# Mixture-of-experts kernel on one core: the first expert tile is built from two units and started around the last routing

## The chip, the core and the metric

One core of a Trainium2 chip. The engines that matter here are PE (TensorE, matrix products and transposes), DVE (VectorE), ACT (ScalarE), POOL (GpSimd, which also issues the scattering DMAs) and SP (SyncE, which issues most loads). Each runs its own program in order and waits on semaphores. The metric is the device time of one execution in microseconds.

## What is computed

Four sequences of 256 tokens of width 128 pass through a gated block of three dense layers, then through a top-2-of-8 mixture of experts. Cut to what matters:

```python
# block 1, per sequence b, x of (256, 128)
s0, s1 = relu(x @ swi[0]) @ swo[0], relu(x @ swi[1]) @ swo[1]
eo = relu(x @ wi[label[b]]) @ wo[label[b]]
w = softmax(relu(concat(eo[0], s0[0], s1[0]) @ g1) @ g2)      # from the first token alone
X = eo * w[0] + s0 * w[1] + s1 * w[2]
# block 2, over all 1024 tokens
topv, topi = top_k(X @ Wg + bg, 2)
p = softmax(topv)
out = X
for e in range(8):
    h = silu(X * p @ W1[e]) * (X * p @ W3[e])                 # for the pairs that chose e
    out = out + (h @ W2[e] where topi == e)
return x + out
```

## The kernel before

**Units.** Block 1 runs sequence by sequence; a sequence is a unit `u`, from 0 to 3. On PE, `up` makes the hidden layer in pieces, `down(u, q, h)` multiplies source `q` (two shared ones and CHOSEN) for the token half `h`, four products of two passes each. Only half 0 is needed for the gate (`gate_hidden`, `gate_logits` on PE; `gate_input`, `gate_spread`, `gate_max`, `gate_weights` on DVE; an Exp on ACT). DVE then mixes the three sources with `combine` into `yT`, PE's `route` gives logits and token rows, DVE's `choose` picks two experts per token, ACT and DVE make the pair weights, PE's `ranks` and DVE's `slots` give each pair its row in the DRAM table `slot_rows`. POOL's `scatter(u)` writes the rows, four indirect DMAs a unit.

**Expert tiles.** Each expert has its own region of `slot_rows`. Tiles of 128 pairs of one expert are read back by SP (`load_tile`), transposed on PE (`transpose_x`), split into a high and a low part by ACT (`slot_x_hi`) and DVE (`slot_x_lo`), multiplied by W1 and W3 (`slot_up`, three passes each), gated by `silu` on ACT and `gated_hidden` on DVE, transposed again (`transpose_h`) and multiplied by W2 (`slot_down`). The first four tiles (HEAD) are written out; the rest run in a loop of six tiles and a tail. 20 tiles are used in the runs here.

**Two tables.** Which expert and which rows a tile has stands in `tile_exp` and `tile_row`, worked out on DVE by chains of tiny operations. The first five tiles (EARLY) are full after three units, so their table is made during unit 3 (`early_experts`, `early_rows`). The other 18 entries (LATE) need the last unit's counts: `early_used`, `late_count`, `late_past`, `late_experts`, `late_rows`, interleaved with the DVE steps of tiles 0 to 2. The semaphore `s_tab` counts the parts: 1 and 2 for the early table, 3 and 4 for `late_experts`, 5 for `late_rows`. PE reads `tile_exp` into a register ahead of each tile (`expert_of`), and ahead of step 3 also the number of tiles (`count_used`), for which it waits until `s_tab` is 4. SP waits for 5, reads the row of tile 5, then the count, then loads the tile.

**Padding.** What an expert's region has behind its last row is filled by `pad_slots`: SP for six experts, ACT for two, one behind its step 0 and one behind its step 1. Each takes a register read and a DMA of 66 KB, and all wait for `padding_rows` on DVE. Tiles from number 5 on wait until the padding has landed.

**Order.** Everything is in hand-written order. After unit 3's products PE does `warm(20)` (products with no use), the transposes of tiles 0 and 1, `route(3)`, `slot_up(0)`, `ranks(3)`, `totals`, and the steps.

Of the kernel before, what the change touches and what calls it, by code (L numbers as in the profile page):

```python
# [14 lines left out]
P = 128  # L15
# [4 lines left out]
def adaln_ffn_kernel(nc, x, labels, cond_wi, cond_wo, swi, swo, g1, g2, Wg, bg, W1, W2, W3, out):  # L20
# [24 lines left out]
    SLOT_ROWS = E * REGION + P  # L45
# [4 lines left out]
    EARLY = -(-((T - S) * TOPK - E * (P - 1)) // P)  # L50
    LATE = TILES - EARLY
# [20 lines left out]
    with ExitStack() as ctx:  # L72
# [26 lines left out]
        total_ps = [small[0:1, 64:64 + E], banks[1][0:1, 0:E]]  # L99
# [40 lines left out]
        denom = sb("denom", [P, TPB])  # L140
        chosen = sb("chosen", [P, NT, TOPK, E], BF16)
# [27 lines left out]
        tl_late = sb("tl_late", [1, LATE])  # L169
        tile_row = sb("tile_row", [1, TILES], I32)  # L170
# [24 lines left out]
        s_rows_out = [sem(f"rows_scattered{i}") for i in range(2)]  # L195
# [27 lines left out]
        s_pno = sem("pair_numbers_copied")  # L223
        s_tab, s_padrow = sem("tile_table_ready"), sem("padding_rows_ready")
# [4 lines left out]
        def f32(ap):  # L229
            return ap.bitcast(F32)  # L230

        def count_used(eng):

            eng.wait_ge(s_tab, 3)
            return eng.value_load(tiles_used[0:1, 0:1], min_val=ALWAYS, max_val=TILES)
# [5 lines left out]
        SP_PADS = 6  # L241
# [11 lines left out]
        def _(sp):  # L253
# [42 lines left out]
            sp.dma_start(slot_rows[E * REGION:, :], pad[:, :]).then_inc(s_fill, 16)  # L296
# [24 lines left out]
            used = count_used(sp)  # L321
            sp.wait_ge(s_fill, 16 * (E + 1))
            sp.wait_ge(s_rows_out[1], 16 * TOPK * TPB)
            for j in range(EARLY, STEPS):
                load_tile(0, j, late_row if j == EARLY else None)
            with sp.Fori(1, TILES // STEPS) as n:
                for i in range(STEPS):
                    load_tile(n, i)
# [29 lines left out]
        def _(pool):  # L358
# [29 lines left out]
            pool.memset(tl_ahead[:, 0:1], 0.0).then_inc(s_const, 1)  # L388

# [10 lines left out]

            def scatter(u):
                pool.wait_ge(s_row, 2 * (u + 1))
                pool.wait_ge(s_pw, u + 1)
                pool.wait_ge(s_slot, u + 1)
                for r in range(TOPK * TPB * u, TOPK * TPB * (u + 1)):
                    pool.indirect_dma_start(slot_rows[:, :], bass.IndirectOffsetOnAxis(slot_u[:, r:r + 1], 0),  # L406
                                            rows[:, r, :], None).then_inc(s_rows_out[u == NU - 1], 16)
# [25 lines left out]
            lo_parts(7)  # L433
            add_base(0, NT - TPB)
            scatter(3)
# [20 lines left out]
        def _(act):  # L456
# [62 lines left out]
            for u in range(1, NU):  # L519
# [22 lines left out]
                gate_exp_of(u)  # L542
# [54 lines left out]
        def _(dve):  # L597
# [43 lines left out]

            def combine(u):
# [12 lines left out]
                ins.then_inc(s_yT, 1)  # L655

# [44 lines left out]
            def past_experts(tiles, n):  # L701

                link(V.tensor_tensor(tl_pre[:, :, :], upto[:, :, :], tiles[:, :].unsqueeze(1).to_broadcast([1, E, E]), ALU.mult))
                link(V.tensor_reduce(tl_cum[:, :], tl_pre[:, :, :], AX_X, ALU.add))
                link(V.tensor_tensor(tl_past[:, 0:n, :], tl_cum[:, :].unsqueeze(1).to_broadcast([1, n, E]),
# [476 lines left out]
```

## Time and profile before

| | us |
|---|---|
| median of 3 runs (133.49 to 134.27) | 133.9 |
| the profiled execution, its own time | 132.68 |
| its span, first to last instruction | 130.8 |
| PE busy | 112.1 (86%) |
| DVE / ACT / POOL busy | 60.3 / 65.7 / 55.9 |

The span has four parts: block 1 until about 54 us, the routing of the last unit until about 59 us, the expert tiles until about 118 us, and the reading back and summing of the pairs. All places below are microseconds from the start of the span. A row of the timeline gives the start, the duration, the engine, the line and the tiles; in square brackets stands how long the engine had been idle and what ended that.

### The profile page before, as it was taken

Reading aid. Unit: us, or ns where it says so; the run is one execution under the profiler, and the core shown is the slowest. Engines: PE = TensorE matmul, PEld = TensorE weight load, DVE = VectorE, ACT = ScalarE, POOL = GpSimd, SP = SyncE. Lnnn points to the kernel's source line nnn. Section 1 sums busy time; section 2 is a strip of 40 time slices with the busy share of each in tenths; the row PEclk is TensorE's granted clock in tenths of the full one; section 3 lists DMA queues with packets and bytes.
Section 4 is the critical chain, followed back from the end, with each engine's and each line's share of the span. In section 5 each row is a group of like instructions: output and inputs, shape, how many; then the busy total and the mean of one; then the engine's idle time right before and its main releaser. Section 6 shows DMA issues by size and latency. Waiting matters only on the chain.

```text
span 130.8 us, 2992 instructions
## 1 busy us (share of the span) xinstructions
PE 112.1 (86%) x854; PEld 101.6 (78%) x855; DVE 60.3 (46%) x221; ACT 65.7 (50%) x139; POOL 55.9 (43%) x71
## 2 busy tenths in 40 slices
PE   6898999999999899888985999999999999991000
PEld 6798999999999799766873998888999888890000
DVE  0500367525755634676980555333345543440063
ACT  3584578867845840177532654564556445530000
POOL 6230740389178758905833333332443333446000
PEclk9999999999999999999999999999999999999555
DMA  4999999999302001222422222111112000001373
GB/s 88 311 283 334 368 363 379 382 316 298 106 21 66 1 21 57 62 55 70 116 81 65 67 63 60 27 29 23 41 39 56 32 20 25 20 23 45 93 279 122
DMA packets 18434, 16.04 MB, mean 123 GB/s; under 512 B 2272, under 2 KB 14565, under 8 KB 18418
## 3 DMA queue, kind: packets, MB, share of 16 engines
q1 hardware_dynamic: 16976, 13.57, 34.1%
q0 software_dynamic: 1152, 2.13, 5.1%
q8 instruction: 9, 0.15, 0.4%
q10 hardware_dynamic: 290, 0.14, 0.4%
q14 instruction: 7, 0.06, 0.2%
HBM read 12.57 MB, written 3.52 MB: 123 GB/s over the span
## 4 chain that ended last, share of the span: by engine, by line
PE 61%; DMA 13%; DVE 10%; issue 5%; ACT 4%; POOL 3%; SPq 2%; POOLq 0%
PE cond_out L951 12%; PE bank L1072 6%; PE small L1081 5%; PE bank L1081 5%; PE cond_out L895 5%; PE cond_out L893 5%; PE cond_out L894 5%; PE bank L893 4%; DMA wi_raw<-slot_rows 3%; DMA wi_raw<-pair_out 3%; PE bank L894 3%; PE bank L895 3%; DMA wi_raw<-in_L_cond_swi 3%; POOL slot_rows L406 2%; DMA slot_rows<-rows,slot_u 2%
## 5 line engine op out<-in xcount | busy, mean ns | idle before, releaser
L441 POOL DMA_INDIRECT pair_out<-y_sb,pair_no x20 | 19.7, 983 | 35.2 <-DVE y_sb L825 32.8
L951 PE MATMUL cond_out<-h_sb,wo_sb 128*128 128x128 f32 x192 | 24.6, 279 | 0.3 <-ACT h_sb L481 0.3
L406 POOL DMA_INDIRECT slot_rows<-rows,slot_u x16 | 16.2, 1011 | 19.5 <-DVE slot_u L698 15.9
L951 PEld LDWEIGHTS cond_out<-h_sb,wo_sb 128*128 128x128 f32 x192 | 22.7, 192 | 0.7 <-issue 0.5
L549 ACT ACTIVATE h_sb<-cond_out,wi_raw 128x512 f32<-128x512 f32 x20 | 13.7, 686 | 18.1 <-PE cond_out L895 18.1
L893 PE MATMUL cond_out<-w_hi,slot_xlo 128*128 x40 | 17.5, 437 | 0.0
L811 DVE TENSOR_TENSOR slot_xlo<-tokens_ps,slot_xhi 128x128 fp32r<-128x128 f32 x18 | 5.2, 289 | 24.3 <-ACT slot_xhi L545 24.3
L481 ACT ACTIVATE h_sb<-bank 128x512 f32<-128x512 f32 x22 | 13.0, 598 | 6.0 <-PE bank L895 5.3
L895 PE MATMUL cond_out<-w_hi,slot_xhi 128*128 x40 | 15.8, 396 | 0.0
L894 PE MATMUL cond_out<-w_lo,slot_xhi 128*128 x40 | 15.7, 391 | 0.0
L817 DVE SCALAR_TENSOR_TENSOR h_sb<-cond_out,wi_raw,h_sb 128x512 f32<-128x512 f32 x20 | 14.8, 740 | 0.0
L553 ACT ACTIVATE h_sb<-bank 128x512 f32<-128x512 f32 x20 | 11.9, 597 | 5.1 <-PE bank L1072 5.0
L893 PE MATMUL bank<-xT_hi,wi_lo 128*128 128x256 f32 x44 | 13.5, 308 | 0.8 <-DVE wi_lo L615 0.7
L1072 PE MATMUL bank<-wg_ident,h_sb 128*128 128x128 f32 x80 | 12.2, 274 | 0.4 <-issue 0.4
L894 PE MATMUL bank<-xT_lo,wi_hi 128*128 128x256 f32 x44 | 12.4, 282 | 0.0
L895 PE MATMUL bank<-xT_hi,wi_hi 128*128 128x256 f32 x44 | 12.4, 282 | 0.0
L1072 PEld LDWEIGHTS bank<-wg_ident,h_sb 128*128 128x128 f32 x80 | 9.2, 141 | 2.3 <-DVE h_sb L817 0.8
L1081 PE MATMUL small<-w_sb,h_sb 128*128 x80 | 10.7, 276 | 0.0
L1081 PE MATMUL bank<-w_sb,h_sb 128*128 x80 | 10.6, 275 | 0.0
L1081 PEld LDWEIGHTS small<-w_sb,h_sb 128*128 128x128 f32 x80 | 9.7, 192 | 0.1
L1081 PEld LDWEIGHTS bank<-w_sb,h_sb 128*128 128x128 f32 x80 | 9.7, 192 | 0.0
L415 POOL TENSOR_TENSOR w_lo<-w_raw,w_hi 128x1024 fp32r<-128x1024 f32 x4 | 9.5, 2368 | 0.1
(129 smaller groups left out, 180.0 us busy)
## 6 DMA issues: line engine op xcount, KB each, us to landing
w_raw<-in_L_ffn_W SPq DMA_DIRECT2D x16, 256.0 KB, 4.9
w_sb<-in_L_ffn_W SPq DMA_DIRECT2D x8, 256.0 KB, 5.8
wi_raw<-slot_rows SPq DMA_DIRECT2D x20, 66.0 KB, 1.9
wi_raw<-in_L_cond_wi SPq DMA_DIRECT2D x4, 256.0 KB, 4.5
wo_sb<-in_L_cond_wo SPq DMA_DIRECT2D x4, 256.0 KB, 5.7
wi_raw<-pair_out SPq DMA_DIRECT2D x4, 256.0 KB, 3.9
wi_raw<-in_L_cond_swi SPq DMA_DIRECT2D x2, 256.0 KB, 3.5
wo_sb<-in_L_cond_swo SPq DMA_DIRECT2D x2, 256.0 KB, 4.2
```

Of the source, the lines that this page charges most:

```text
L406: pool.indirect_dma_start(slot_rows[:, :], bass.IndirectOffsetOnAxis(slot_u[:, r:r + 1], 0), rows[:, r, :], None).then_inc(s_rows_out[u == ...
L441: pool.indirect_dma_start(pair_out[:, :], bass.IndirectOffsetOnAxis(pair_no[:, j % STEPS:j % STEPS + 1], 0), y_sb[:, j % OUTS, :], None, b ...
L481: A(h_sb[:, q, p * KP * S:(p + 1) * KP * S], hidden_bank(g)[:, :], ACT.Relu).then_inc(s_relu, 1)
L549: A(act1[:, p, :], u1_ps[p], ACT.Silu, scale=slot_x[:, i, D + 1:D + 2]).then_inc(s_silu, 1)
L553: A(hidT[:, p, :], hT_ps[:, :], ACT.Copy).then_inc(s_hTc, 1)
L817: V.scalar_tensor_tensor(hid[:, p, :], u3_ps[p], slot_x[:, i, D + 1:D + 2], act1[:, p, :], ALU.mult, ALU.mult).then_inc(s_mul, 1)
L893: mm(o, lhs[1], rhs[0], start=start, stop=False)
L894: mm(o, lhs[0], rhs[1], start=False, stop=False)
L895: return mm(o, lhs[0], rhs[0], start=False, stop=stop)
L951: ins = mm(o, wo_sb[:, wi_of(u, q), k, :], h_sb[:, q, k * S + h * P:k * S + (h + 1) * P], start=(k == 0), stop=(k == KC - 1))
L1072: ins = tr(hT_ps[:, k * P:(k + 1) * P], hid[:, p, k * P:(k + 1) * P], ident[:, :])
L1081: ins = mm(y_ps[p][:, 0:D], hidT[:, p, k * P:(k + 1) * P], w, start=(k == 0), stop=(k == KC - 1))
```

## The change

Tile 0 is now taken from the first expert that has 128 pairs after two units. `first_full`, `first_past`, `first_table` (DVE, during units 2 and 3) give its expert and row; SP loads it once the first two units' rows have landed. The early table then covers tiles 1 to 4 (NEXT) and leaves tile 0 out (`tl_first`). The semaphore counts move: `s_tab` is 1 and 2 for tile 0, 3 and 4 for the early table, 5 for the rows of the late table, 6 and 7 for the number of tiles and the late experts.

On PE the second half of unit 3's `down` comes behind the transpose of tile 0; `gate_hidden(3)` and `gate_logits(3)` stand between pieces of it, W1 of tile 0 stands ahead of `route(3)` and W3 behind it; `warm(20)` becomes `warm(10)`, behind tile 1's transpose. On DVE `combine` of unit 3 is done in two halves. The last unit's pair weights no longer come from Exp on ACT and four DVE operations: POOL takes the difference of the top two logits, ACT applies Silu to it, DVE the reciprocal, and POOL multiplies and subtracts. Silu's table is so loaded right behind the last gate's Exp. The late table has its rows first and its experts behind step 2, and each is one operation shorter (a second padding block of 128 rows makes the upper limit on rows needless). ACT's padding of experts 5 and 6 comes ahead of `slot_x_hi(2)`, that of expert 7 behind step 1; SP has five. The low part of expert 7's weights moves from POOL to DVE. Cut to its core:

```diff
@@ SP
-            first_rows = [row_of(j) for j in range(EARLY - 1)]
-            sp.wait_ge(s_rows_out[0], 16 * TOPK * TPB * (NU - 1))
-            for j in range(EARLY):
-                load_tile(0, j, first_rows[j] if j < len(first_rows) else None)
+            r = row_of(0)
+            sp.wait_ge(s_rows_out[0], 16 * TOPK * TPB * (NU - 2))
+            load_tile(0, 0, r)
+            sp.wait_ge(s_tab, 4)
+            next_rows = [row_of(j) for j in range(FIRST, EARLY)]
+            sp.wait_ge(s_rows_out[1], 16 * TOPK * TPB)
+            for j in range(FIRST, EARLY):
+                load_tile(0, j, next_rows[j - FIRST])
             pad_slots(sp, range(SP_PADS))
             sp.wait_ge(s_tab, 5)
             late_row = row_of(EARLY)
-            used = count_used(sp)
@@ ACT
             slot_x_hi(0, 0)
+            gate_exp_of(NU - 1)
+            A(silu_first[:, :], f32(xT_hi[:, 0:1]), ACT.Silu)
+            silu(0, 0, 0)
             slot_x_hi(1, 1)
             rows_of(NU - 1)
-            pair_exp_of(NU - 1)
-            A(gate_sum[:, :], gate_sum[:, :], ACT.Silu)
-            for j in range(HEAD):
+            last_pair_silu()
+            pad_slots(act, range(SP_PADS, E - 1))
+            slot_x_hi(2, 0)
+            for j in range(1, HEAD):
                 step(j, j % 2, j)
-                pad_slots(act, range(SP_PADS + j, E)[:1])
+                if j == 1:
+                    pad_slots(act, range(E - 1, E))
@@ DVE
-            combine(NU - 1)
+            gate_input(NU - 1)
+            early_used()
+            gate_spread(NU - 1)
             slot_x_lo(0, 0)
+            gate_max(NU - 1)
+            gate_weights(NU - 1)
+            combine_half(NU - 1, 0)
+            combine_half(NU - 1, 1)
+            choose(NU - 1)
             slot_x_lo(1, 1)
-            choose(NU - 1)
             count_choices(NU - 1)
-            pair_weights(NU - 1)
+            gap_reciprocal()
             slots(NU - 1)
             padding_rows()
             step(0, 0)
-            early_used()
             late_count()
+            late_cumulated()
             step(0, 1)
-            late_past()
+            late_rows()
+            step(0, 2)
             late_experts()
-            step(0, 2)
-            late_rows()
@@ PE
+            transpose_x(0, 0, 0)
             pe.wait_ge(s_tab, 1)
             expert = {0: expert_of(0)}
-            warm(20)
-            transpose_x(0, 0, 0)
+            down(NU - 1, 0, 1, 0, 2)
+            gate_hidden(NU - 1)
+            down(NU - 1, 0, 1, 2, KC)
+            gate_logits(NU - 1)
+            down(NU - 1, 1, 1)
+            pe.wait_ge(s_tab, 3)
+            expert[1] = expert_of(1)
+            down(NU - 1, CHOSEN, 1)
...
+            slot_up(0, 0, expert[0], U1)
+            route(NU - 1)
+            slot_up(0, 0, expert[0], U3)
             transpose_x(1, 0, 1)
-            route(NU - 1)
...
+            slot_up(1, 1, expert[1], U1)
+            pe.wait_ge(s_row, 2 * NU)
+            transpose_x(2, 0)
+            slot_up(1, 1, expert[1], U3)
-            for j in range(HEAD):
+            for j in range(1, HEAD):
                 if j == HEAD - 1:
-                    pe.wait_ge(s_tab, 4)
+                    pe.wait_ge(s_tab, 7)
                     used = count_used(pe)
```

In ACT's program, from the last gate's Exp on, before (h_sb written at L549 is `silu`, slot_xhi at L545 `slot_x_hi`, TENSOR_LOAD the register read):

```order
L485 ACTIVATE small,gate_sum<-small,gate_nmax 128x3 [waits gate_max_ready]
L545 ACTIVATE slot_xhi<-bank 128x128 [waits slot_x_transposed] x2
L491 ACTIVATE rows<-tokens_ps 128x2x128 [waits logits_ready]
L491 ACTIVATE rows<-tokens_ps 128x2x128
L496 ACTIVATE exp<-top_v 128x1 [waits top_values_ready]
L496 ACTIVATE exp<-top_v 128x1
L568 ACT_TABLE_LOAD
L568 ACTIVATE gate_sum<-gate_sum 128x1
L549 ACTIVATE h_sb<-cond_out,wi_raw 128x512 [waits slot_up1_done]
L545 ACTIVATE slot_xhi<-tokens_ps 128x128 [waits slot_x_transposed]
L247 TENSOR_LOAD pad_row [waits padding_rows_ready]
```

and the same stretch now:

```order
L516 ACTIVATE small,gate_sum<-small,gate_nmax 128x3 [waits gate_max_ready]
L603 ACT_TABLE_LOAD
L603 ACTIVATE silu_first<-xT_hi 128x1
L586 ACTIVATE h_sb<-cond_out,wi_raw 128x512 [waits slot_up1_done]
L582 ACTIVATE slot_xhi<-bank 128x128 [waits slot_x_transposed]
L522 ACTIVATE rows<-tokens_ps 128x2x128 [waits logits_ready]
L522 ACTIVATE rows<-tokens_ps 128x2x128
L578 ACTIVATE exp<-gap 128x2 [waits gap_of_top_two_ready]
L256 TENSOR_LOAD pad_row [waits padding_rows_ready]
```

The table load now stands ahead of the last routing, and the padding's register read, with its DMA and a second such pair, ahead of tile 2's `slot_x_hi` instead of behind it.

In DVE's program, the stretch of the late table before (the rows of L815, L817 and L825 are the steps of the tiles):

```order
L797 TENSOR_REDUCE tl_exp<-tl_past 1x18
L798 TENSOR_SCALAR tile_exp<-tl_exp 1x18 [waits dve_step]
L815 COPY pair_no<-wi_raw 128x1 [waits silu_ready]
L817 SCALAR_TENSOR_TENSOR h_sb<-cond_out,wi_raw,h_sb 128x512 [waits slot_up_done]
L811 TENSOR_TENSOR slot_xlo<-tokens_ps,slot_xhi 128x128 [waits slot_x_hi_ready]
L825 COPY y_sb<-bank 128x128 [waits slot_down_done]
L802 SCALAR_TENSOR_TENSOR tl_skip<-tl_used,tl_all 1x8
L710 TENSOR_TENSOR tl_skips<-tl_past,tl_skip 1x144 [waits dve_step]
L712 TENSOR_REDUCE tl_sum<-tl_skips 1x18 [waits dve_step]
L805 SCALAR_TENSOR_TENSOR tl_row<-tl_sum,tl_late 1x18 [waits dve_step]
L807 TENSOR_SCALAR tile_row<-tl_row 1x18 [waits dve_step]
```

and now:

```order
L900 SCALAR_TENSOR_TENSOR tl_skip<-tl_used,tl_all 1x8 [waits dve_step]
L776 TENSOR_TENSOR tl_skips<-tl_past,tl_skip 1x144 [waits dve_step]
L778 TENSOR_REDUCE tl_sum<-tl_skips 1x18 [waits dve_step]
L903 SCALAR_TENSOR_TENSOR tile_row<-tl_sum,tl_late 1x18 [waits dve_step]
L917 COPY pair_no<-wi_raw 128x1 [waits silu_ready]
L919 SCALAR_TENSOR_TENSOR h_sb<-cond_out,wi_raw,h_sb 128x512 [waits slot_up_done]
L913 TENSOR_TENSOR slot_xlo<-tokens_ps,slot_xhi 128x128 [waits slot_x_hi_ready]
L927 COPY y_sb<-bank 128x128 [waits slot_down_done]
L907 TENSOR_SCALAR tiles_used<-tl_cum 1x1
L909 TENSOR_REDUCE tile_exp<-tl_past 1x18
```

The rows, for which SP waits, are now ahead of the step of tile 2, and the experts, for which PE waits, behind it; before it was the other way round.

## Rows read from the trace of the kernel before

**Rows 1.** Busy time by stretch: from:to, length, busy (instructions) by engine, granted clock

```profile
core 0: us, PE busy (x) PEld busy (x) DVE busy (x) ACT busy (x) POOL busy (x), PEclk, DMA share, GB/s
...
58.60:66.50 7.90, 6.75 (x37) 5.20 (x37) 6.65 (x29) 5.24 (x11) 4.63 (x5) 1.00 0.33 94
...
66.50:71.10 4.60, 2.93 (x19) 2.35 (x19) 1.63 (x6) 1.28 (x2) 2.00 (x2) 1.00 0.19 51
...
71.10:88.40 17.30, 17.28 (x114) 15.06 (x114) 7.82 (x24) 9.36 (x18) 5.16 (x6) 1.00 0.20 53
```

**Rows 2.** Chain that ended last, 53 to 72 us: start, length, engine or DMA

```profile
58.01 1.28 ACT L568
...
67.23 0.27 SPq L304
...
67.79 0.28 SPq L235
...
68.56 2.49 DMA wi_raw<-slot_rows
```

**Rows 3.** Timeline of the last gate and routing: gate, combine, route, choice, padding rows

```profile
51.72 0.29 DVE L631 TENSOR_SCALAR gate_hid<-tokens_ps 128x128 f32<-128x128 f32 x1 [1.28 <-PE tokens_ps L965]
...
52.41 0.30 PEld L972 LDWEIGHTS small<-g_sb,gate_hid 128*128 128x128 f32 x2
...
54.42 1.00 DVE L652 SCALAR_TENSOR_TENSOR yT<-cond_out,gate_w,yT 128x256 f32<-128x256 f32 x2
...
55.96 0.53 PEld L981 LDWEIGHTS tokens_ps<-wg_ident,yT 128*128 128x128 f32 x4
...
57.65 0.19 DVE L674 TENSOR_TENSOR chosen<-small,top_i 128x32 bf16<-128x32 f32 x1
...
58.17 0.15 DVE L685 TENSOR_SCALAR denom<-exp 128x2 f32<-128x2 f32 x1
...
58.81 0.18 DVE L695 TENSOR_TENSOR picked<-chosen,small 128x32 f32<-128x32 bf16 x1
...
59.13 0.14 DVE L783 TENSOR_TENSOR pad_row<-bank,expert_base 1x8 int32<-1x8 f32 x1
```

**Rows 4.** Timeline of DMA issues: a weight load, then the padding on SP and ACT

```profile
15.95 1.51 SPq L273 DMA_DIRECT2D w_raw<-in_L_ffn_W  x1
...
60.01 6.06 SPq L248 DMA_DIRECT2D slot_rows<-pad  x6
...
60.51 0.40 ACTq L248 DMA_DIRECT2D slot_rows<-pad  x1
...
65.74 0.33 SPq L248 DMA_DIRECT2D slot_rows<-pad  x1
```

**Rows 5.** Timeline of DVE from tile 2's slot_x_lo to the end of the late table

```profile
60.84 0.28 DVE L811 TENSOR_TENSOR slot_xlo<-tokens_ps,slot_xhi 128x128 fp32r<-128x128 f32 x1
...
61.04 0.15 DVE L738 TENSOR_SCALAR tl_ahead<-tl_cum 1x8 f32<-1x8 f32 x1
...
61.55 0.21 DVE L786 TENSOR_TENSOR tl_cmp<-bank,full_tiles 1x64 f32<-1x64 f32 x1
...
64.35 0.61 DVE L798 TENSOR_SCALAR tile_exp<-tl_exp 1x18 int32<-1x18 f32 x1
...
64.89 0.13 DVE L815 COPY pair_no<-wi_raw 128x1 uint32<-128x1 uint32 x1
...
66.00 0.14 DVE L802 SCALAR_TENSOR_TENSOR tl_skip<-tl_used,tl_all 1x8 f32<-1x8 f32 x1
...
66.84 0.17 DVE L805 SCALAR_TENSOR_TENSOR tl_row<-tl_sum,tl_late 1x18 f32<-1x18 f32 x1
...
67.04 0.17 DVE L807 TENSOR_SCALAR tile_row<-tl_row 1x18 int32<-1x18 f32 x1
```

**Rows 6.** Timeline of PE: ahead of step 3, and tile 5's transpose

```profile
66.53 0.42 PEld L1072 LDWEIGHTS bank<-wg_ident,h_sb 128*128 128x128 f32 x4 [0.80 <-DVE h_sb L817]
...
71.09 0.14 PEld L1053 LDWEIGHTS tokens_ps<-wg_ident,wi_raw 128*128 128x128 f32 x1 [2.05 <-DMA wi_raw<-slot_rows]
```

More of the change, by code:

```diff
@@ L194, in adaln_ffn_kernel @@
         s_fill = sem("slots_padded")
-        s_rows_out = [sem(f"rows_scattered{i}") for i in range(2)]
+        s_rows_out = [sem(f"rows_scattered{i}") for i in range(3)]
         s_tile = [sem(f"tile_loaded{p}") for p in range(STEPS)]
@@ L294, in _ @@
             sp.wait_ge(s_pad, 2)
-            sp.dma_start(slot_rows[E * REGION:, :], pad[:, :]).then_inc(s_fill, 16)
+            for r in range(E * REGION, SLOT_ROWS, P):
+                sp.dma_start(slot_rows[r:r + P, :], pad[:, :]).then_inc(s_fill, 16)
             for e in range(B - 1, E):
@@ L541, in _, with last_pair_silu @@
                         chosen_wi_hi(u + 1)
-                gate_exp_of(u)
+                if u < NU - 1:
+                    gate_exp_of(u)
+            def last_pair_silu():
+                act.wait_ge(s_gap, 1)
+                A(exp2[:, :], gap[:, :], ACT.Silu).then_inc(s_rex, TPB)
             def slot_x_hi(j, p):
@@ L640, in gate_weights, with combine_half @@
                 link(V.tensor_scalar(gate_w[:, u, :], gate_exp, gate_rec[:, 0:1], None, ALU.mult))
+            def combine_half(u, h):
+                y = yT[:, h * P:(h + 1) * P]
+                if h == 1:
+                    dve.wait_ge(s_down, SRC * (u + 1))
+                else:
+                    dve.wait_ge(s_log, u)
+                for q in range(SRC):
+                    w = gate_w[:, u, GATE_OF[q]:GATE_OF[q] + 1]
+                    o = cond_out[:, u % 2, h * BANK + q * P:h * BANK + (q + 1) * P]
+                    if q == 0:
+                        ins = V.tensor_scalar(y, o, w, None, ALU.mult)
+                    else:
+                        ins = V.scalar_tensor_tensor(y, o, w, y, ALU.mult, ALU.add)
+                    if q < SRC - 1 or h == 0:
+                        link(ins)
+                    else:
+                        ins.then_inc(s_yT, 1)
             def combine(u):
@@ L655, in combine, with gap_reciprocal @@
                 ins.then_inc(s_yT, 1)
+            def gap_reciprocal():
+                dve.wait_ge(s_gap, 1)
+                V.reciprocal(denom[:, :], gap[:, :]).then_inc(s_grec, 1)
             def choose(u):
@@ L936, in up, with down @@
                 ins.then_inc(s_up, 1)
-            def down(u, q, h):
+            def down(u, q, h, first=0, last=KC):
                 if h == 0:
@@ L949, in down @@
                 o = cond_out[:, u % 2, h * BANK + q * P:h * BANK + (q + 1) * P]
-                for k in range(KC):
+                for k in range(first, last):
                     ins = mm(o, wo_sb[:, wi_of(u, q), k, :], h_sb[:, q, k * S + h * P:k * S + (h + 1) * P],
                              start=(k == 0), stop=(k == KC - 1))
-                if h == 1:
+                if h == 1 and last == KC:
                     ins.then_inc(s_down, 1)
-                elif q == CHOSEN:
+                elif h == 0 and q == CHOSEN:
                     ins.then_inc(s_half, 1)
@@ L1056, in expert_of, with slot_up @@
                 return pe.value_load(tile_exp[0:1, bass.ds(j, 1)], min_val=0, max_val=E - 1)
-            def slot_up(j, p, e):
+            def slot_up(j, p, e, which=slice(0, 2)):
                 pe.wait_ge(s_sxc, j + 1)
@@ L1061, in slot_up @@
                     pe.wait_ge(s_mul, j - 1)
-                for o, c, done in ((u1_ps[p], 0, s_tu1), (u3_ps[p], H, s_tu)):
+                for o, c, done in ((u1_ps[p], 0, s_tu1), (u3_ps[p], H, s_tu))[which]:
                     hi = w13_hi[:, bass.ds(e, 1), c:c + H].rearrange("p a h -> p (a h)")
```

162 lines of the change are left out of this document (114 added, 48 removed).

## The prediction

> **What bounds the kernel now.** I read the busy time by stretch first. From 71.1 us on PE is busy 17.28 of 17.30 us with six tiles, at a granted clock of 1.00 (2.4 GHz) [rows 1]: the loop of expert tiles is bound by PE, and the change touches nothing in it. So the end moves by as much as the moment moves at which PE starts the loop with the transpose of tile 5, 71.09 us [rows 6]. Ahead of it PE idles: 1.15 of 7.90 us between 58.6 and 66.5, and 1.67 of 4.60 us between 66.5 and 71.1 [rows 1]. Then the chain that ended last. It runs from the last routing through ACT's load of the Silu table (1.28 us), DVE's late table, whose rows are written at 67.04 + 0.17 = 67.21 us [rows 5], two register reads on SP (0.56 us from 67.23 to 67.79, 0.77 us from there to the DMA) and the load of tile 5 (2.49 us) to 71.09 [rows 2]. PE itself had done its work by 71.09 - 2.05 + about 0.25 for the last pass, 69.3 us [rows 6]. It therefore waits for the late table, and the question is when that is ready and what PE still has to do by then.
>
> **The last gate and routing.** Before, the gate's hidden vector was spread at 51.72 + 0.29 = 52.01 us, but PE came to the product behind it only at 52.41, since eight passes of `down(1, 1)` stood ahead [rows 3]. Now four passes do, and PE comes in time: 0.35 us earlier. Four more passes move behind the hidden product, which is worth up to 0.4 us, but DVE's `gate_input` still stands behind the early table; I take 0.15. Against that, `combine` in halves is six operations of 128 columns at 0.28 + 0.04 us (a DVE operation of that size with a PSUM input, [rows 5]) in place of three at 0.5 us [rows 3]: 0.4 us later. Before, `yT` was ready at 54.42 + 1.00 = 55.42 us and `route` started at 55.96, behind two transposes that had waited for their tiles [rows 3]; now only three passes of tile 0 stand there, and PE has done them by then: 0.48 us earlier. The new tiny operations in units 2 and 3 have no row. Bounds: nothing, where they lie in waits of DVE, and two of the size of `pad_row` (0.14 us, [rows 3]); I take 0.1 later. Sum: -0.35 - 0.15 + 0.4 - 0.48 + 0.1 = -0.48, so the choice of experts comes at 57.17 instead of 57.65 us.
>
> **The pair weights.** They take DVE from 58.17 to 58.81 us, 0.64 us between the choice and the slots [rows 3]. Now `slot_x_lo(1)` (0.20 us to the next start, 60.84 to 61.04, [rows 5]) and one reciprocal (about 0.2) stand there: 0.24 us earlier. The padding rows, written at 59.13 + 0.14 = 59.27 us, are then ready at 59.27 - 0.48 - 0.24 = 58.55 us. The four tiny operations on POOL and the Silu on ACT lie ahead of the last scatter alone. POOL's own have no row; the scatter is not last at tile 5, and they may take about a microsecond more than the four DVE operations they replace (0.64) before it is. The table load of 1.28 us leaves the path: it now runs while DVE mixes the sources, and `silu(0)` lies ahead of the choice. What it gave before was the wait for tile 0's gating. That wait goes, but another comes in its place.
>
> **ACT's padding.** It now stands ahead of `slot_x_hi(2)`, and behind that wait DVE's `slot_x_lo(2)`, the whole late table, and PE's next transpose, all in their queues. SP shows the price: 0.74 us from the padding rows (59.27) to the first issue (60.01), and (65.74 - 60.01) / 5 = 1.15 us from one issue to the next [rows 4]; ACT's own issue is 0.40 us [rows 4]. Two of them take 0.74 + 1.15 + 0.40 = 2.29 us, to 60.84. With 0.28 us for `slot_x_hi(2)`, taken like the DVE pass of its size, DVE can start `slot_x_lo(2)` at 61.15 us; before it did at 60.84 [rows 5]. The 0.7 us won ahead of this is so lost again. Lower bound: if the reads run ahead or overlap the issues, two issues and one read remain, 2 x 0.40 + 0.56 = 1.36 us, and DVE starts at 60.2. [...] I take 2.29, the rows that come from a standing start like here.
>
> **The late table.** From `slot_x_lo(2)` to the last row DVE needed 67.21 - 60.84 = 6.37 us, with the steps of tiles 1 and 2 in it [rows 5]. Out of this go `early_used` (61.04 to 61.55, 0.51), the limit on the experts (64.35 to 64.89, 0.54) and that on the rows (66.84 to 67.04, 0.20) [rows 5]. Left are 6.37 - 1.25 = 5.12 us to the last entry, now the experts: 61.15 + 5.12 = 66.27 us. The rows are written ahead of step 2 (64.89 to 66.00, 1.11, [rows 5]) and two short operations (about 0.35), at 64.8 us, 2.4 us earlier than before.
>
> **Where the stall goes.** Tile 5's load no longer ends last. SP's five paddings start at 58.55 + 0.74 and the fifth is issued at 63.9; the sixth before, issued at 65.74, had landed when SP went on at 68.56, so a padding lands within 2.8 us [rows 2, 4]. The load goes out by 66.9 and ends by 69.4. But PE now waits for all seven parts of the table ahead of step 3. Before, it waited for the experts, written at 64.35 + 0.61 = 64.96, read two registers and started `transpose_h(2)` at 66.53: 1.57 us [rows 5, 6]. Now the experts come at 66.27, so this starts at 67.84, with PE idle for more than a microsecond. From there `transpose_h(2)`, `slot_down(1)` and `slot_up(4)` took 69.3 - 66.53 = 2.77 us [rows 6]: 67.84 + 2.77 = 70.61 us for tile 5's transpose, against 71.09. That is 0.48 us earlier; the tiles that follow, and the reading back, move by the same. PE's new idle times, this one and one of about 1.6 us ahead of tile 2, are no longer than the 1.67 us that left the granted clock at 1.00 [rows 1], so I charge nothing for the clock.
>
> The SP read of 0.56 us [rows 2] fits the Trainium skill, which in "DMA: Bandwidth & Descriptors", section "Latency and other measured facts", gives a floor of about 600 ns for loading a register from memory; PE's pair, at 1.57 us, is above twice that. By the page two reads are an estimated 1.2 us, `transpose_h(2)` would start 0.37 us sooner, and the time would be 0.37 us lower than my forecast.
>
> The sum is made against the profiled execution (132.68 us, 130.8 of it span and 1.9 around it). That is 1.2 us below the median of the runs (133.9), so I carry the difference and not the level to the median: 133.9 - 0.48 = **133.4 us**, 0.4% lower. About 0.5%, 0.67 us here, is what a measurement of this kernel can tell from no change, so the likeliest case lies within it, near its edge. Its own range is 133.1 to 133.9.
>
> **Rivals.** (1) The gain comes through. ACT's two paddings cost near their lower bound: DVE starts 0.9 us earlier, the experts are there at 65.35, PE has `slot_up(3)` behind it at about the same moment and reaches tile 5 at 69.7, just behind its load (69.4). That is 1.4 us earlier, 132.5. Parts of it, with a front that gives 0.2 us more, already make it measurable. For it: ACT has nothing else to do ahead of the padding, so its reads could be under way early. Against it: SP, which has nothing else either, needs an even 1.15 us [rows 4]. Together 0.38.
>
> (2) Slower: one of ACT's two padding issues stalls. Place: ACT's queue ahead of `slot_x_hi(2)`, with DVE and PE behind it. Price: 1.1 us for an issue like the one of 1.51 us [rows 4], one to one into the chain: 133.4 + 1.1 = 134.5; two give 135.6. It decides from 0.48 us on, and is measurable as slower from 1.15 us. For it: SP, ACT and POOL issue into the DMA engines at the same time there. Against it: their share is 0.33 between 58.6 and 66.5 us [rows 1]. 0.13.
>
> (3) The change doesn't do what it says: tile 0 is not there when PE reaches its transpose, which heads PE's queue ahead of the last unit's gate. Every microsecond of that is one on the path; a second would leave 134.4. Its table waits for a gap of DVE in unit 2 and for SP's read and load (0.77 + 2.49 us, [rows 2]), which I expect to be over well before. 0.05.
>
> **How the numbers follow.** The forecast has 0.44; rival 1 and its parts 0.38 (faster); rivals 2 and 3 0.18, of which 0.13 are measurably slower, the rest within 0.5%. That makes faster 0.38, same 0.49, slower 0.13. The range leaves out the deepest of rival 1 and the two-stall case: 132.4 to 134.5.
>
> **What would show it.** Tile 5's transpose at 70.6 instead of 71.09; PE idle ahead of step 3 with a release by the table, not by a DMA; the two ACT issues between 59 and 61 us with `slot_x_hi(2)` right behind; the table load near 53 us; the choice at about 57.2. Wrong if PE's transpose of tile 0 or tile 5 ends a wait for a DMA, if `slot_x_lo(2)` starts before 60.5 or after 61.8 us, or if the loop's tiles take another time than before.

## The result, and the profile of the changed kernel

The change makes the kernel slower: 134.01 us (median of 20 runs, 133.06 to 136.19) against 132.93 us for the kernel before (20 runs, 131.91 to 135.03). The ratio is 1.0073, interval 1.0046 to 1.0101. The medians are over all executions; the ratios, here and below, compare only those of either kernel in the faster of its two states, so a ratio need not be that of the two medians. (The 133.9 us on which the forecast was put were the median of the first three runs of before.) The profiled execution took 133.79 us, against 132.68.

The loop of expert tiles is as it was. Busy time by stretch of the changed kernel, columns as in [rows 1]:

```profile
core 0: us, PE busy (x) PEld busy (x) DVE busy (x) ACT busy (x) POOL busy (x), PEclk, DMA share, GB/s
58.60:66.50 7.90, 6.19 (x36) 4.82 (x37) 5.46 (x22) 3.20 (x7) 5.21 (x7) 1.00 0.36 106
66.50:71.10 4.60, 2.52 (x18) 2.02 (x17) 2.13 (x8) 1.28 (x2) 1.01 (x1) 1.00 0.15 44
71.10:88.40 17.30, 17.30 (x117) 15.34 (x116) 7.99 (x25) 9.38 (x18) 5.88 (x6) 1.00 0.19 50
```

From 71.1 us on PE is again busy throughout. Ahead of it PE has lost work: it idles 1.71 us in the first stretch (1.15 before) and 2.08 us in the second (1.67 before). PE's rows show where, in its timeline between 62 and 73 us (start, length, engine, line, operation, and in brackets the idle time ahead with its releaser):

```profile
62.21 0.33 PE L1165 MATMUL tokens_ps<-wg_ident,wi_raw 128*128 128x128 f32 x1 [1.62 <-DVE slot_xlo L913]
...
69.42 0.63 PE L1184 MATMUL bank<-wg_ident,h_sb 128*128 128x128 f32 x4 [2.08 <-DVE h_sb L919]
...
72.18 0.27 PE L1165 MATMUL tokens_ps<-wg_ident,wi_raw 128*128 128x128 f32 x1
```

Tile 5's transpose, 71.09 before [rows 6], comes at 72.18. It waits for nothing now; the wait sits one step earlier, ahead of `transpose_h(2)`. The bracket names `gated_hidden` of tile 2 (hid, L919) as releaser; experiment 2 shows that it is the late table, for which PE waits in the same place. DVE's rows from the choice to the table's end, to be laid beside [rows 3, 5]:

```profile
57.74 0.19 DVE L738 TENSOR_TENSOR chosen<-small,top_i 128x32 bf16<-128x32 f32 x1
...
58.90 0.15 DVE L886 TENSOR_TENSOR pad_row<-bank,expert_base 1x8 int32<-1x8 f32 x1
...
61.87 0.29 DVE L913 TENSOR_TENSOR slot_xlo<-tokens_ps,slot_xhi 128x128 fp32r<-128x128 f32 x1 [2.10 <-ACT slot_xhi L582]
...
64.16 0.80 DVE L898 TENSOR_TENSOR tl_past<-tl_cum,tile_no 1x144 f32<-1x144 f32 x1
65.00 0.57 DVE L900 SCALAR_TENSOR_TENSOR tl_skip<-tl_used,tl_all 1x8 f32<-1x8 f32 x1
...
66.26 0.17 DVE L903 SCALAR_TENSOR_TENSOR tile_row<-tl_sum,tl_late 1x18 int32<-1x18 f32 x1
...
67.53 0.26 DVE L909 TENSOR_REDUCE tile_exp<-tl_past 1x18 int32<-1x126 f32 x1
```

Two things stand out: 2.10 us of idle DVE ahead of `slot_x_lo(2)`, and two operations on one partition, `tl_past` and `tl_skip`, that took 0.80 and 0.57 us; `tl_skip` took 0.14 us before [rows 5]. ACT's rows explain the first. ACTq is the queue that issues DMAs:

```profile
59.99 1.52 ACTq L257 DMA_DIRECT2D slot_rows<-pad  x2
61.55 0.28 ACT L582 ACTIVATE slot_xhi<-tokens_ps 128x128 fp32r<-128x128 f32 x1 [2.98 <-issue]
```

The two paddings hold `slot_x_hi(2)` to 61.55 us, with DVE and PE behind it. For the second, POOL's rows at that time:

```profile
63.71 0.96 POOL L437 DMA_INDIRECT slot_rows<-rows,slot_u  x1 [0.30 <-issue]
64.69 0.86 POOL L442 TENSOR_TENSOR x_tok<-rows,x_tok 128x256 f32<-128x256 f32 x1
```

The last scatter and the last addition to `base` (which lies on `x_tok`) run beside the two slow DVE operations. In the profile before, the one slow operation there was the limit on the experts, 0.61 us from 64.35 us on [rows 5], and POOL's addition ran beside that one:

```profile
64.85 0.74 POOL L411 TENSOR_TENSOR x_tok<-rows,x_tok 128x256 f32<-128x256 f32 x1
```

### The profile page after: what moved, and what is told of

It reads as the page before. It is cut to its first block, busy times and chain, and to the rows that moved or that the text cites. A ratio compares the mean times of both kernels' runs of the same rounds, so it can differ in the third digit from the quotient of the medians.

```text
span 132.0 us, 2994 instructions
## 1 busy us (share of the span) xinstructions
PE 111.4 (84%) x845; PEld 100.7 (76%) x846; DVE 62.8 (48%) x231; ACT 65.6 (50%) x138; POOL 55.0 (42%) x76
## 4 chain that ended last, share of the span: by engine, by line
PE 67%; DVE 11%; DMA 8%; issue 4%; ACT 3%; SPq 2%; ACTq 2%; POOL 1%; POOLq 0%
PE cond_out L1058 15%; PE small L1193 6%; PE bank L1184 6%; PE cond_out L1000 6%; PE cond_out L1002 6%; PE cond_out L1001 6%; PE bank L1193 5%; PE bank L1000 4%; DMA wi_raw<-in_L_cond_wi 3%; DMA wi_raw<-pair_out 3%; PE bank L1001 3%; PE bank L1002 3%; PE tokens_ps L1088 2%; PE tokens_ps L1072 2%; DMA pair_out<-y_sb,pair_no 2%
## 5 line engine op out<-in xcount | busy, mean ns | idle before, releaser
L437 POOL DMA_INDIRECT slot_rows<-rows,slot_u x16 | 16.7, 1042 | 15.9 <-DVE slot_u L762 11.8
L919 DVE SCALAR_TENSOR_TENSOR h_sb<-cond_out,wi_raw,h_sb 128x512 f32<-128x512 f32 x20 | 14.8, 740 | 0.0
L1000 PEld LDWEIGHTS bank<-xT_hi,wi_lo 128*128 128x128 f32 x44 | 8.3, 190 | 1.4 <-DVE xT_lo L652 0.8
```

The costliest lines, as they stand in the source:

```text
L919: V.scalar_tensor_tensor(hid[:, p, :], u3_ps[p], slot_x[:, i, D + 1:D + 2], act1[:, p, :], ALU.mult, ALU.mult).then_inc(s_mul, 1)
L1000: mm(o, lhs[1], rhs[0], start=start, stop=False)
```

## The experiments

All edits are made on the changed kernel, but for 8, on the kernel before, and 9, on the kernel of 7. Executions of the same code start a few tenths earlier or later: ACT rounds the first chosen weights at 7.39 to 8.30 us in the twelve profiles here, ahead of all that the change touches. So the table also gives tile 5's transpose counted from that moment. Ratios are to the kernel before, run on the same chip; as the chips differ between the rows (1 to 4, 5 to 8, 9 and 10 share one each), kernels are compared by their ratios, not by their medians.

| kernel | rounding | tile 5 | from rounding | median us | ratio (95%) |
|---|---|---|---|---|---|
| before | 7.86 | 71.09 | 63.23 | 132.93 | 1 |
| changed | 8.05 | 72.18 | 64.13 | 134.01 | 1.0073 (1.0046 to 1.0101) |
| 1 paddings | 7.95 | 70.53 | 62.58 | 132.42 | 0.9981 (0.9942 to 1.0020) |
| 2 table wait | 7.53 | 69.48 | 61.95 | 132.24 | 0.9978 (0.9941 to 1.0015) |
| 3 base | 8.15 | 71.37 | 63.22 | 133.25 | 0.9991 (0.9946 to 1.0036) |
| 4 combine | 7.39 | 73.27 | 65.88 | 135.51 | 1.0138 (1.0063 to 1.0212) |
| 5 warm | 7.90 | 72.12 | 64.22 | 134.15 | 1.0030 (0.9988 to 1.0072) |
| 6 experts first | 7.84 | 69.79 | 61.95 | 131.62 | 0.9899 (0.9859 to 0.9940) |
| 7 three edits | 7.95 | 68.70 | 60.75 | 130.53 | 0.9791 (0.9750 to 0.9833) |
| 8 before, base | 7.41 | 70.70 | 63.29 | 132.42 | 0.9925 (0.9885 to 0.9965) |
| 9 gate first | 8.07 | 68.85 | 60.78 | 131.11 | 0.9854 (0.9795 to 0.9914) |
| 10 changed again | 8.30 | 73.78 | 65.48 | 135.17 | 1.0172 (1.0115 to 1.0229) |

From the rounding the change costs 0.90 us, near the 0.73% (0.97 us) of the ratio. The theory: the change's new waits form one chain, ACT's paddings, DVE's late table (stalled beside POOL), PE's wait for all of it ahead of step 3. The rivals: tile 5's load still ends last; or the front of the program is what got slower.

**1. The paddings behind `slot_x_hi(2)` again.**

```diff
-        SP_PADS = 5
+        SP_PADS = 6
...
-            pad_slots(act, range(SP_PADS, E - 1))
             slot_x_hi(2, 0)
+            pad_slots(act, range(SP_PADS, E - 1))
```

> The changed kernel with ACT's two paddings behind `slot_x_hi(2)` again and the sixth padding back on SP's queue. Theory (the two paddings hold DVE's late table, and PE behind it, one to one): `slot_x_lo(2)` starts at about 60.3 us instead of 61.87, the last part of the late table is there 1.0 to 1.5 us before 67.79, and tile 5's transpose comes 1.0 to 1.5 us before 72.18; the time falls by about 1.2 us. Rival A (the paddings lie in slack, and what ends last is PE or the late DVE operations beside POOL): within 0.3 us of the changed kernel. Rival B (SP's sixth padding pushes tile 5's load back by 1.15 us until the load ends last again, as before the change): tile 5's transpose ends a wait for the DMA, near 70.5 to 71.1.

DVE's rows of this run, from tile 2's `slot_x_lo` to the table's last part:

```profile
60.13 0.29 DVE L913 TENSOR_TENSOR slot_xlo<-tokens_ps,slot_xhi 128x128 fp32r<-128x128 f32 x1 [0.47 <-ACT slot_xhi L582]
...
62.91 0.29 DVE L898 TENSOR_TENSOR tl_past<-tl_cum,tile_no 1x144 f32<-1x144 f32 x1
63.23 0.15 DVE L900 SCALAR_TENSOR_TENSOR tl_skip<-tl_used,tl_all 1x8 f32<-1x8 f32 x1
...
64.07 0.68 DVE L903 SCALAR_TENSOR_TENSOR tile_row<-tl_sum,tl_late 1x18 int32<-1x18 f32 x1
...
65.86 0.26 DVE L909 TENSOR_REDUCE tile_exp<-tl_past 1x18 int32<-1x126 f32 x1
```

PE's rows, `transpose_h(2)` and tile 5's transpose:

```profile
67.77 0.63 PE L1184 MATMUL bank<-wg_ident,h_sb 128*128 128x128 f32 x4 [1.68 <-DVE h_sb L919]
...
70.53 0.27 PE L1165 MATMUL tokens_ps<-wg_ident,wi_raw 128*128 128x128 f32 x1
```

`slot_x_lo(2)` is 1.74 us earlier, the table 1.67, tile 5 1.65: the paddings were paid one to one, slightly more than expected. The table itself became no shorter (5.99 us from `slot_x_lo(2)` to its end, 5.92 in the changed kernel), although `tl_past` and `tl_skip` are short again: they now lie ahead of POOL's addition, at 64.62 us here. For one part DVE waits 0.51 us ahead of the step in between. For the other the stall has moved on: `tile_row`, 0.17 us in the changed kernel, took 0.68 us here, next to the same addition. PE still idles 1.68 us ahead of step 3, and the transpose waits for no DMA, so rival B falls although the load went out no earlier (67.18 against 67.20 us).

**2. PE's wait for the table behind step 3.**

```diff
-                if j == HEAD - 1:
-                    pe.wait_ge(s_tab, 7)
-                    used = count_used(pe)
                 expert[j + 1] = expert_of(j + 1)
...
+            pe.wait_ge(s_tab, 7)
             with pe.Fori(0, LOOPS) as n:
...
+            used = count_used(pe)
             others(ALWAYS - 1, experts_carried(), 0)
```

> The changed kernel with PE's wait for the whole table moved from ahead of step 3 to ahead of the loop, and PE's read of the number of tiles behind the loop (step 3 needs neither: tile 4's expert is in the early table). Theory (the chain ends in that wait): `transpose_h(2)` starts near 67.2 us instead of 69.42, right behind `slot_up(3)` and hid(2), tile 5's transpose comes near 70.0 instead of 72.18, and the time falls by 2.0 to 2.2 us, below the kernel before. Rival A (tile 5's load, issued at 67.20, is next within a few tenths): the transpose ends a wait for that load at 69.5 to 70.5, and the gain is 1.7 us or more but not more than the load allows. Rival B (what made the change slower lies ahead of 60 us, and the wait only collects it): at most 0.5 us.

The same two rows of PE in this run:

```profile
66.72 0.63 PE L1184 MATMUL bank<-wg_ident,h_sb 128*128 128x128 f32 x4
...
69.48 0.27 PE L1165 MATMUL tokens_ps<-wg_ident,wi_raw 128*128 128x128 f32 x1
```

Neither row has idle time ahead of it any more: it was the table that held `transpose_h(2)`, not hid, and the load is not next. From the rounding tile 5 is 2.18 us earlier, as the theory says. The time fell less (by some 1.3 us, from the two ratios). The loop and its tail, 46.99 us from tile 5's transpose to PE's last pass before and after the change, took 47.57 here: of the 0.58 us more, 0.47 are idle time of PE right behind the loop, at 104.54 us, where the register read now stands. Experiment 7 puts that read ahead of the loop, and has 46.99 again.

**3. The last addition to `base` later on POOL.**

```diff
             scatter(3)
-            add_base(NT - TPB, NT)
...
                     store_pairs(j)
+                    if j == 1:
+                        add_base(NT - TPB, NT)
```

> The changed kernel with POOL's addition of the last 256 columns of `base` moved from behind the last scatter to behind the second store of pairs. Theory (two DVE operations of the late table are held by POOL's work: `tl_past` took 0.80 us instead of 0.29, `tl_skip` 0.57 instead of 0.14): `tl_skip` takes 0.14 us again; `tl_past` too, if the addition and not the scatter held it. The table is 0.4 to 0.9 us earlier, and so is tile 5's transpose. Rival A (the last scatter alone holds DVE): `tl_past` stays at 0.8, `tl_skip` is free, 0.4 us. Rival B (the long durations come from the operations' operands, not from POOL): nothing moves, within 0.1 us.

DVE's rows of the two operations that were slow:

```profile
64.28 0.28 DVE L899 TENSOR_TENSOR tl_past<-tl_cum,tile_no 1x144 f32<-1x144 f32 x1
64.60 0.15 DVE L901 SCALAR_TENSOR_TENSOR tl_skip<-tl_used,tl_all 1x8 f32<-1x8 f32 x1
```

Both are short again, though the last scatter still runs beside `tl_past` (63.82 to 64.78 us). So the addition held both, also `tl_past`, which would have ended 0.24 us ahead of the start that the profile gives for it (POOL's spans are rough there). Tile 5 comes 0.91 us earlier from the rounding. Rivals A and B fall.

**4. One mixing in place of two halves.**

```diff
-            combine_half(NU - 1, 0)
-            combine_half(NU - 1, 1)
+            combine(NU - 1)
```

> The changed kernel with the last unit's mixing in one piece (three operations of 256 columns) instead of two halves (six of 128). Theory as the forecast had it (the halves cost their extra DVE time): `yT` is ready 0.77 us before 56.04, the choice and all behind it too, and the time falls by 0.7 us. Rival (the halves only fill the time until PE's last pass of `down(2, 1)`, which ends near 54.4 us, since the change moved more passes behind the gate's products): the mixing starts at 54.4, `yT` comes at 55.9, and the time moves by 0.1 us or less.

DVE's rows of the mixing's start and of the logits:

```profile
54.01 0.48 DVE L710 TENSOR_SCALAR yT<-cond_out,gate_w 128x256 f32<-128x256 f32 x1 [0.95 <-PE cond_out L1057]
...
56.36 0.17 DVE L726 TENSOR_TENSOR logits<-tokens_ps,bg_sb 128x16 f32<-128x16 f32 x1 [0.82 <-PE tokens_ps L1087]
```

The mixing waits 0.95 us for PE's last pass of `down(2, 1)`, the chosen source's second half. From unit 2's logits to the last unit's it took 12.82 us, in the changed kernel 12.66: the halves gain 0.16 us, and the rival holds. The run then shows what was not expected; the granted clock in it, by stretch (columns as above):

```profile
66.00:68.00 2.00, 0.86 (x4) 0.37 (x2) 2.00 (x7) 0.69 (x1) 0.11 (x1) 1.00 0.05 11
68.00:70.00 2.00, 1.08 (x7) 1.11 (x8) 0.00 (x1) 0.22 (x1) 0.90 (x1) 0.80 0.23 63
70.00:72.00 2.00, 2.00 (x9) 1.90 (x9) 0.29 (x1) 0.38 (x1) 0.00 (x0) 0.50 0.24 60
72.00:74.00 2.00, 2.00 (x12) 1.63 (x12) 0.11 (x1) 0.97 (x2) 0.99 (x1) 0.84 0.25 64
```

After its idle stretches of 1.60 and 2.06 us PE ran at 0.50, that is 1.2 GHz, from about 69 to 72.5 us. From `transpose_h(2)` to tile 5's transpose it took 4.35 us (68.92 to 73.27) in place of 2.76: 1.6 us that have nothing to do with the mixing.

**5. PE kept busy in its idle stretches.**

```diff
+            warm(24, banks[0])
             for j in range(1, HEAD):
                 if j == HEAD - 1:
+                    warm(28, small[:, 2 * P:])
                     pe.wait_ge(s_tab, 7)
```

> The changed kernel with PE kept busy in its two idle stretches: 24 products of 128 columns behind `slot_up(1)` (PE idle 1.62 us ahead of tile 3's transpose) and 28 ahead of the wait for the whole table (idle 2.08 us); the products go to PSUM columns that nothing reads. They put nothing earlier. Theory (the idle stretches now and then take the granted clock down, as in the run with one mixing, where it read 0.80 and 0.50 between 68 and 72 us; the forecast charged nothing for this): tile 5's transpose stays within 0.2 us of 72.18 in a profile with the clock at 1.00, but the executions of 135 to 136 us that the changed kernel shows are gone, and its median falls by 0.3 to 0.6 us. Rival (those executions have another cause, or the table alone sets the time): the spread of 133.1 to 136.2 us stays, and the median with it.

Tile 5's transpose came at 72.12 us, 64.22 from the rounding, at a granted clock of 1.00. None of its 12 executions was above 134.62 us, where five of 20 of the changed kernel, on another chip, were at 135.01 to 136.19. The mean granted clock of each execution says the same: 0.952 to 0.955 in the six longest of those 20 (134.56 us and up), 0.957 to 0.968 in the other 14, 0.959 to 0.971 in the 12 here. That speaks for the theory; but the median, which was to fall by 0.3 to 0.6 us, did not (134.15). The clock goes with the long executions, and is not what makes the usual ones slow.

**6. The experts ahead of the rows again.**

```diff
-            late_rows()
-            step(0, 2)
-            late_experts()
+            late_experts()
+            late_rows()
+            step(0, 2)
```

(`tl_past` goes with `late_experts`; PE waits for the sixth part of the table, SP for the seventh.)

> The changed kernel with the late experts and the count of tiles right behind `tl_past`, the rows behind them, all ahead of step 2; PE then waits for the experts alone, SP for the rows. Theory (what PE waits for ahead of step 3 ends the chain, so rows ahead of experts was the dear order): the experts are there at 65.6 to 65.9 instead of 67.79 us, `transpose_h(2)` starts at 67.3 to 67.6, tile 5's transpose at 70.1 to 70.4; the time falls by about 1.9 us. Rival A (tile 5's load, for rows that are 0.5 us later, ends last): the transpose ends a wait for the DMA, and the gain is under 1.5 us. Rival B (the order is not what costs; the paddings and POOL do): under 0.5 us.

DVE's rows around the experts:

```profile
63.97 0.80 DVE L898 TENSOR_TENSOR tl_past<-tl_cum,tile_no 1x144 f32<-1x144 f32 x1
64.81 0.14 DVE L900 TENSOR_SCALAR tiles_used<-tl_cum 1x1 int32<-1x1 f32 x1
64.88 0.26 DVE L902 TENSOR_REDUCE tile_exp<-tl_past 1x18 int32<-1x126 f32 x1
65.07 0.31 DVE L905 SCALAR_TENSOR_TENSOR tl_skip<-tl_used,tl_all 1x8 f32<-1x8 f32 x1
```

And PE's, `transpose_h(2)` and tile 5's transpose:

```profile
67.02 0.64 PE L1184 MATMUL bank<-wg_ident,h_sb 128*128 128x128 f32 x4
...
69.79 0.27 PE L1165 MATMUL tokens_ps<-wg_ident,wi_raw 128*128 128x128 f32 x1
```

The experts are there at 65.14 us, earlier than expected, though `tl_past` still pays for the stall (0.80 us), and PE no longer idles ahead of step 3. Tile 5's transpose is 2.18 us earlier from the rounding, and waits for no load. With all else as in the changed kernel, this order alone makes it 1.0% faster than the kernel before.

**7. Three edits at once:** the paddings as in 1 (but five on SP, one on ACT behind `slot_x_hi(2)` and two behind step 1), the addition as in 3, PE's wait and its read ahead of the loop.

```diff
+            pe.wait_ge(s_tab, 7)
+            used = count_used(pe)
             with pe.Fori(0, LOOPS) as n:
```

> The changed kernel with three edits at once: ACT's paddings behind `slot_x_hi(2)` (one there, two behind step 1, SP keeps five), the last addition to `base` behind the second store of pairs, and PE's wait for the whole table with its read of the count behind step 3, ahead of the loop. Theory (the three costs are links of one chain, so PE no longer waits there): `slot_x_lo(2)` at 60.2, the table complete by 65.5, `transpose_h(2)` at 66.0 without idle time, tile 5's transpose at 68.7 to 69.2; about 3 us below the changed kernel and 1.5 to 2.0 us below the kernel before. Rival A (tile 5's load or the two reads at the loop's start are next): tile 5's transpose waits and comes at 69.5 to 70.3. Rival B (the edits overlap fully, any one is enough): no better than the best of them alone, 132.2 us.

PE's rows, `transpose_h(2)` and tile 5's transpose:

```profile
65.96 0.60 PE L1185 MATMUL bank<-wg_ident,h_sb 128*128 128x128 f32 x4
...
68.70 0.27 PE L1166 MATMUL tokens_ps<-wg_ident,wi_raw 128*128 128x128 f32 x1
```

PE runs from tile 3's transpose at 63.08 us into the loop without a gap, and the time is 2.1% below the kernel before. Tile 5 is 3.38 us earlier from the rounding; 1, 2 and 3 alone gave 1.55, 2.18 and 0.91, 4.64 in sum, so they overlap in part, as links of one chain do. Neither rival holds.

**8. The kernel before, with POOL's addition later** (the edit of 3).

> The kernel before, with one edit: the last addition to `base` on POOL behind the second store of pairs. It tells what the 0.61 us of the limit on the experts was, which the forecast took out together with that operation. Theory (POOL's addition held whichever DVE operation ran beside it): this operation takes 0.15 to 0.2 us, the late table is 0.4 us earlier, and tile 5's load and its transpose (71.09) with it: 0.3 to 0.4 us less. Rival A (the operation itself is long): it stays at 0.6. Rival B (held, but tile 5's load waits for SP's sixth padding, not for the table): the operation is short and the time stays.

DVE's rows of the limit on the experts, and of what follows it:

```profile
65.00 0.16 DVE L799 TENSOR_SCALAR tile_exp<-tl_exp 1x18 int32<-1x18 f32 x1
65.09 0.13 DVE L816 COPY pair_no<-wi_raw 128x1 uint32<-128x1 uint32 x1
```

PE's rows of the first two tiles' transposes, ahead of the routing, and of tile 5's:

```profile
56.36 0.56 PE L1054 MATMUL bank<-wg_ident,wi_raw 128*128 128x128 f32 x2 [1.89 <-DMA wi_raw<-slot_rows]
...
70.70 0.33 PE L1054 MATMUL tokens_ps<-wg_ident,wi_raw 128*128 128x128 f32 x1 [1.01 <-DMA wi_raw<-slot_rows]
```

The limit on the experts took 0.16 us instead of 0.61, and from `slot_x_lo(2)` to the last row the table took 67.40 - 61.55 = 5.85 us instead of 6.37. So rival A falls. The time fell by 0.75% (0.35 to 1.15%, that is 0.5 to 1.5 us), more than the 0.3 to 0.4 us expected, and the profile does not show how much of this is the table's. Its transpose is no earlier from the rounding. PE waited 1.89 us for the loads of the first tiles ahead of the routing, where the profile of before shows 0.65 in two waits; this wait, which the change removes, differs between the two profiles. What the logits were late by it (1.16 us from the rounding) came back in the table and in tile 5's load, which took 1.90 us here and 2.49 before [rows 2].

**9. Unit 2's gate input ahead of `first_full`**, on the kernel of 7.

```diff
-                    first_full()
                     gate_input(u)
+                    first_full()
```

> The kernel with the three edits (130.53 us), and in unit 2 `first_full` behind `gate_input(2)` instead of ahead of it. Theory (the tiny operation with its wait for `totals(2)` sits on the gate's path of unit 2; this is the term that the forecast took at 0.1 us): from the rounding of unit 2's chosen weights to its gate's exponential the time goes from 4.15 us back towards 3.86, as in the kernel before; everything behind moves by 0.2 to 0.3 us, the time by the same, to 130.3. Rival A (the three operations ahead of the gate's maximum are what delays it): 4.15 stays. Rival B (unit 2's path has slack ahead of the last unit): the exponential comes earlier, and the choice of the last unit does not.

It stayed, 4.14 us (36.88 to 41.02), so the place of `first_full` is not what costs there. Rival A expected the same, but DVE waits for PE behind the three operations that it blames, ahead of the gate's maximum:

```profile
40.82 0.16 DVE L678 TENSOR_REDUCE gate_nmax<-small 128x1 f32<-128x3 f32 x1 [0.27 <-PE small L1080]
```

From the gate's first product on PE to that maximum the changed kernel takes 1.88 us (38.90 to 40.78), as does the kernel before (38.44 to 40.32). The time is lost ahead of it, in PE's rows. First in the changed kernel:

```profile
35.03 2.84 PE L1058 MATMUL cond_out<-h_sb,wo_sb 128*128 128x128 f32 x24
37.80 0.17 PE L1110 MATMUL small<-prior,ones_bf 128*1 128x8 bf16 x1
37.90 1.16 PE L1058 MATMUL cond_out<-h_sb,wo_sb 128*128 128x128 f32 x8
38.90 0.73 PE L1072 MATMUL tokens_ps<-gate_in,g_sb 128*128 128x1 f32 x6
```

and in the kernel before:

```profile
34.87 3.74 PE L951 MATMUL cond_out<-h_sb,wo_sb 128*128 128x128 f32 x32
38.44 0.73 PE L965 MATMUL tokens_ps<-gate_in,g_sb 128*128 128x1 f32 x6
```

The same 32 passes took 3.57 us in one piece and 3.87 with `totals(2)` between the 24th and the 25th. No run takes `totals(2)` out. The time of this run, 131.11 us, is no better than that of 7.

**10. The changed kernel once more**, on the chip of 9.

> The changed kernel itself, once more, on the chip of the run beside it. Theory (chain over the table, not the state of one chip): 1.0073 times the kernel before within its interval, some 3.4 us above the kernel with three edits, and again single executions of 135 us and more. Rival (the difference between before and after was the first chip's): ratio at 1.00 or under.

It is slower here too, by more: 1.7%. Its profile shows the fall of the clock that 4 showed (busy time by stretch):

```profile
70.00:72.00 2.00, 2.00 (x13) 1.89 (x12) 0.29 (x1) 0.60 (x1) 0.00 (x0) 0.69 0.27 74
72.00:74.00 2.00, 2.00 (x7) 1.43 (x6) 0.00 (x0) 0.69 (x1) 0.99 (x1) 0.50 0.26 60
```

After idle times of 1.64 and 2.01 us PE took 4.14 us from `transpose_h(2)` (69.64) to tile 5's transpose (73.78).

## Why the prediction was wrong

The forecast was 0.48 us less; the profile shows 1.09 us more at tile 5's transpose, 1.57 us away. The chain was as forecast: ACT's paddings, the late table, PE waiting ahead of step 3, tile 5's load no longer last. Its sizes were not.

- **The choice, 57.17 us; measured 57.74.** 0.19 of this is the start of the run (8.05 against 7.86), which no step could foresee. The tiny operations of units 2 and 3, taken at 0.1, cost 0.27 up to unit 2's logits: not on DVE, where they were looked for, but in PE's queue, around `totals(2)` (9). The last gate and routing, -0.35 - 0.15 + 0.4 - 0.48 = -0.58, measured -0.37 (13.55 instead of 13.92 us from unit 2's logits to the choice). The +0.4 for the halves was wrong in kind: they cost 0.77 us more DVE time (2.29 against 1.52), but a single mixing would be later still, because the passes moved behind the gate's products end only at 54.56 us, 0.85 us after the gate's weights, and a single mixing has to wait for them (4). That bound was missing.
- **The pair weights, -0.24; measured -0.31**, from the choice to the padding rows (1.31 us instead of 1.62). Right. The table load ran at 53.28 us, off the path.
- **ACT's padding, 2.60 us from the padding rows to `slot_x_lo(2)`; measured 2.82** (59.05 to 61.87). The value taken from SP's rows was right to 0.2 us; the lower bound of 1.36 would have misled. (The forecast's own sum, 60.84 + 0.28, is 61.12; it went on with 61.15.) At 61.87 us the start lies past the 61.8 that the forecast had named as a sign of being wrong.
- **"Left are 6.37 - 1.25 = 5.12 us to the last entry": measured 5.92** (61.87 to 67.79). This is the step that failed. Of the 1.25 us taken out, 0.54 was the limit on the experts with its 0.61 us [rows 5], read as that operation's own price. It was a stall beside POOL's addition: without the addition the operation takes 0.16 us, and the next starts 0.09 us behind its start (8). So of the 0.54 us the operation's own price was 0.09. Removing it left the stall to whatever ran there next: `tl_past` and `tl_skip`, 0.94 us above their 0.28 and 0.15 (3), and `tile_row`, 0.51 above its 0.17, once those two were out of the way (1). With the addition moved, the same stretch took 4.99 us (3), 0.13 under the forecast.
- **PE's wait, 1.57 and 2.77 us; measured 1.63 and 2.76.** Right, and the decisive link: with PE's wait one step later (2), or the experts ahead of the rows (6), 2.2 us go. The two register reads fit the forecast's own row, not the 1.2 us estimated there from the Trainium skill ("DMA: Bandwidth & Descriptors", section "Latency and other measured facts").
- **The clock, nothing charged.** The idle time ahead of step 3 became 2.08 us, longer than the 1.67 on which that step leaned. The profiled run kept 1.00, but 4 and 10 show the fall to 1.2 GHz, 1.4 to 1.6 us each time.

The misses add up: 0.19 + 0.17 + 0.21 - 0.07 + 0.22 + 0.80 + 0.06 - 0.01 = 1.57 us. The table's 0.80 is half of it; without it the change, which costs 0.90 us from the rounding, would have been worth about nothing, and not the 0.48 us of the forecast. Of the rivals, none is what happened: ACT's two issues took 0.41 and 0.34 us (rival 2), tile 0 was transposed at 50.53 us without a wait (rival 3), and rival 1 needed cheap paddings. The slower side was given 0.13 for an issue that stalls; it should have been larger, as several terms of the sum (0.4, 0.48, 0.54 us) were about as large as the gain itself.

The stall of `tl_past`, `tl_skip` and `tile_row` agrees with the Trainium skill, "SBUF — State Buffer", section "Who interferes with whom": DVE and GpSimd share a pair of ports under an exclusive lock, and "A DVE instruction with two SBUF inputs contends with a GpSimd instruction that reads SBUF". These three have two such inputs; the reduction `tile_exp`, with one, ran its 0.26 us beside the same addition (6). The limit on the experts, held for 0.61 us in the kernel before, has one such input too, so two inputs are not what all operations held here have in common.

## What to carry to other kernels

An operation that is several times longer than its like (0.61 us among 0.15 to 0.3) is first to be suspected of a stall: look at what the other engines, here POOL, do at that moment, for the stall stays when the operation goes. Where a table serves two readers, the part goes first for which the bound engine waits, and the wait stands at the first instruction that needs it, not a step ahead. Work that is needed only later (POOL's addition, paddings) belongs behind the chain, not into a gap that looks free.

## What was not expected of the hardware

With one product of 8 columns between them, 32 passes of 128 columns took PE 0.30 us longer, though that product's own share is 0.10 (9). Two idle stretches of PE, of 1.6 and 2.0 us, were followed in some executions, and not in the first profile of the changed kernel, with 1.62 and 2.08 us, by a fall of the granted clock to 0.50, worth 1.4 to 1.6 us (4, 10). With a register read on PE behind the loop, the loop and its tail took 0.58 us longer than with the read ahead of it (2, 7).
